# Fifth norm and router logits by groups inside the cross attention, and the expert tiles as a straight program

**Trace summary.** The page is one execution under the profiler, slowest core; times in us unless marked ns, Lnnn a source line. Parts: engine busy times, 40 slices in busy tenths (PEclk is TensorE's granted clock), DMA queues, the critical chain, the costliest instruction groups (busy, mean ns, idle before and its releaser), DMA issues. The chain is left out here.

```text
span 1845.3 us, 23736 instructions
## 1 busy us (share of the span) xinstructions
PE 1642.2 (89%) x8075; PEld 997.3 (54%) x8076; DVE 795.5 (43%) x1843; ACT 704.5 (38%) x1417; POOL 101.0 (5%) x150
## 2 busy tenths in 40 slices
PE   6877879999999999998889999999977998899960
PEld 5755645565555555555445455555545554566640
DVE  3566744147338239246344343333351421333336
ACT  1434431127436436535644545544442110222220
POOL 0000000000100100100100000000000240000015
PEclk9899889999999999999989999999995999999985
DMA  9311201400000000100000000000005621344323
GB/s 283 135 53 60 84 26 68 175 1 1 1 0 1 1 0 1 63 1 17 17 10 13 13 9 18 9 18 1 1 1 184 214 82 48 102 133 129 127 91 107
DMA packets 57694, 106.11 MB, mean 58 GB/s; under 512 B 6074, under 2 KB 36493, under 8 KB 57598
## 3 DMA queue, kind: packets, MB, share of 16 engines
q1 hardware_dynamic: 35518, 70.09, 11.5%
q10 hardware_dynamic: 19008, 27.40, 4.8%
q0 software_dynamic: 3072, 7.34, 1.3%
HBM read 87.77 MB, written 17.04 MB: 57 GB/s over the span
## 5 line engine op out<-in xcount | busy, mean ns | idle before, releaser
L986 PE MATMUL c_ring<-arena 128*128 128x448 f32 x1024 | 391.8, 541 | 3.4 <-DVE arena L1495 3.4
L986 PEld LDWEIGHTS c_ring<-arena 128*128 128x128 f32 x1024 | 192.1, 190 | 186.5 <-issue 179.0
L1757 DVE TENSOR_REDUCE arena<-d_sc_ps 112x2 f32<-112x974 f32 x64 | 75.0, 1172 | 191.2 <-PE d_sc_ps L1130 191.2
L1092 PE MATMUL c_ring<-arena 128*122 128x512 f32 x256 | 123.8, 611 | 5.0 <-ACT arena L1366 5.0
L1076 PE MATMUL c_ring<-arena 128*128 128x487 f32 x256 | 119.1, 594 | 1.7 <-ACT arena L1343 1.7
L1279 ACT ACTIVATE arena<-c_ring,ffn_scale 128x448 f32<-128x448 f32 x64 | 40.2, 633 | 205.4 <-PE c_ring L986 205.3
L972 PE MATMUL c_ring<-x_feat,arena 128*128 128x448 f32 x256 | 100.8, 553 | 0.7 <-PEq L396 0.7
L1393 ACT ACTIVATE arena<-d_sc_ps,arena 112x487 f32<-112x487 f32 x128 | 84.6, 671 | 3.4 <-DVE arena L1757 3.4
L2272 PE MATMUL t_y_ps<-f_weights,t_aT 128*128 (+1 forms) x264 | 67.0, 389 | 12.9 <-issue 10.1
L2343 DVE TENSOR_TENSOR x_feat<-t_gate_ps,t_b 128x352 f32<-128x352 f32 x44 | 23.1, 525 | 125.7 <-PE t_up_ps L2255 78.7
L1142 PEld LDWEIGHTS d_sc_ps<-ident,arena 112*122 112x122 f32 x512 | 50.5, 141 | 47.7 <-issue 47.4
(11 more groups left out here) (325 smaller groups left out, 2683.2 us busy)
## 6 DMA issues: line engine op xcount, KB each, us to landing
t_b<-in_ffn_b ACTq DMA_DIRECT2D x44, 352.0 KB, 3.5
f_weights<-in_ffn_w SPq DMA_DIRECT2D x18, 704.0 KB, 8.0
arena<-in_ctx_tok SPq DMA_DIRECT2D x32, 375.0 KB
arena<-in_ctx_feat SPq DMA_DIRECT2D x16, 375.0 KB, 3.1
d_qk<-in_ctx_tok SPq DMA_DIRECT2D x16, 375.0 KB
sorted_x<-d_qk SPq DMA_DIRECT2D x11, 512.0 KB, 6.1
t_x<-sorted_x ACTq DMA_DIRECT2D x44, 128.0 KB, 3.0
sorted_y<-t_ys ACTq DMA_DIRECT2D x44, 128.0 KB, 3.3
```

The costliest lines, as they stand in the source:

```text
L986: mm = nc.tensor.matmul(ring[:, at, 0:GN], weight[:, c, o * P:(o + 1) * P], src[:, c, :], start=(c == 0), stop=(c == HC - 1))
L1092: mm = nc.tensor.matmul(ring[0:JT, at, :], kvin[:, lane, c, j * JT:(j + 1) * JT], wkv[:, c, INNER:2 * INNER], start=(c == 0), stop=(c == C ...
L1757: nc.vector.tensor_reduce(mx[:, lane, 2 * p:2 * p + 2], sim_ps[0:T, :, 0:NJ], AX.X, ALU.max, negate=True).then_inc(e_maxed, 1)
```

**Timings so far.**

| what | us |
|---|---|
| median of 3 executions | 1845.13 (1841.63 to 1848.57) |
| the profiled execution, its own time | 1847.09 |
| its span in the profile | 1845.3 |
| PE (TensorE matmul) busy | 1642.2 (89%) |
| DVE (VectorE) busy | 795.5 (43%) |
| ACT (ScalarE) busy | 704.5 (38%) |
| POOL (GpSimd) busy | 101.0 (5%) |

**Task.**

```python
x = _layernorm(x + cross_attention(x, ctx))          # the fifth norm
logits = x @ gate_w + gate_b                         # 256 -> 16
probs = softmax(logits); top 2 experts per token, weighted by their probs
routed = sum over the two experts of w * ((silu(x @ w1[e] + b1[e]) * (x @ w3[e] + b3[e])) @ w2[e] + b2[e])
shared = (silu(x @ sw1 + sb1) * (x @ sw3 + sb3)) @ sw2 + sb2
out = _layernorm(x + routed + shared)
```

**Modification.** The block of the fifth norm goes. Its statistics, square root, normalisation and transposes, and the router's logits, are done by groups of four batches inside the loop of the cross attention, some steps after the group's last residual; the last group follows behind the loop. Logits are kept in an SBUF buffer. The gate's weights are fetched at the start of that block and the shared expert's weights behind the last context load, into the end of the arena, which now serves both parts of the kernel (34,816 columns instead of 30,592; some buffers move into it). The expert tiles are 43 instead of 44 and a straight program without a loop; loads and stores move from ScalarE's queue to SyncE's; inputs are four buffers deep, biases and outputs three; TensorE reads the expert's number once per tile instead of twice, and signals behind the gate's matmuls and again behind those of up.

```diff
+def last_norm_units(b):
+    units = []
+    if b >= 2 * GB - 1 and b % GB == GB - 1 and b < NB:
+        units += [(("L", half), b // GB - 1) for half in range(2)]
+    if b >= 2 * GB and b % GB == 0:
+        units += [("G", b // GB - 2)]
+    if b == NB + 1:
+        units += [(("L", half), G - 1) for half in range(2)] + [("G", G - 1)]
+    return units
...
+                def turn_last(n, half):
+                    at = cross_bank(("L", half), n)
+                    for i in range(2):
+                        b = n * GB + 2 * half + i
+                        pe.wait_ge(last_normed, b + 1)
+                        for c in range(C):
+                            mm = nc.tensor.transpose(ring[:, at, (2 * c + i) * T:(2 * c + i + 1) * T],
+                                                     k.x_tok[:, b, c * P:(c + 1) * P], k.ident[0:T, 0:T])
+                    mm.then_inc(e_filled, 1)
+
+                def gate_logits(n):
+                    at = cross_bank("G", n)
+                    pe.wait_ge(gate_loaded, 32)
+                    pe.wait_ge(e_emptied, kept_by_act[e_unit[("L", 1), n]])
+                    for i in range(GB):
+                        out, b = ring[0:T, at, i * E:(i + 1) * E], n * GB + i
+                        for c in range(C):
+                            nc.tensor.matmul(out, k.x_feat[:, c, b * T:(b + 1) * T], gate_w[:, c, :], start=(c == 0), stop=False)
+                        mm = nc.tensor.matmul(out, k.ones[0:1, 0:T], gate_b[:, :], start=False, stop=True)
+                    mm.then_inc(e_filled, 1)
...
+                    last_norm(b)
+                last_norm(NB + 1)
...
+                    if b > GB and b % GB == 1:
+                        root_last(b // GB - 1)
+                    last_norm(b)
+                root_last(G - 1)
+                last_norm(NB + 1)
...
-                dve.wait_ge(e_stats_counted, NB)
+                    if b > GB and b % GB == 1:
+                        centre_last(b // GB - 1)
+                    if b > GB and b % GB == 2:
+                        normalise_last(b // GB - 1)
+                centre_last(G - 1)
+                normalise_last(G - 1)
...
+                sp.wait_ge(joined, 2 * G)
+                load_shared_weights(k, sp, own_loaded)
+                sp.wait_ge(own_loaded, 16 * 7)
...
-TILES += TILES % 2
-SLOTS = TILES * P
+SLOTS = -(-TILES // 4) * 4 * P
...
+                for i in range(TILES + 7):
+                    if i < TILES:
+                        load(i)
+                    if 0 <= i - 2 < TILES:
+                        load_biases(i - 2)
+                    if 0 <= i - 7 < TILES:
+                        store(i - 7)
...
-                pipelined(pe, TILES, 4, body)
+                for i in range(1, TILES + 4):
+                    if i - 1 < TILES:
+                        turn_x(i - 1)
+                    if 0 <= i - 4 < TILES:
+                        turn_a(i - 4)
+                    if 0 <= i - 2 < TILES:
+                        project(i - 2)
+                    if 0 <= i - 4 < TILES:
+                        project_out(i - 4)
...
-            phase_layernorm(k, "ln4_", transpose=True, last=False)
```

More of the change, by code:

```diff
@@ L126, in phase_layernorm @@
[L126 to L187, removed]
@@ L190 @@
+E, INTER = 16, 352
+FC = [(0, 128), (128, 128), (256, INTER - 256)]
+WEXP = 2 * C * INTER + 3 * D
 G, GB = 4, NB // 4
@@ L276, in load_cross_weights, with shared_weights, load_shared_weights @@
     sp.dma_start(affine, k.dram["L1_xattn_affine"]).then_inc(loaded, 16)
+def shared_weights(k):
+    own = k.arena[:, (E - 2) * WEXP:E * WEXP].rearrange("p (e n) -> p e n", e=2)
+    return (own[:, :, 0:2 * C * INTER].rearrange("p e (w n) -> p e w n", w=2 * C),
+            own[:, :, 2 * C * INTER:WEXP].rearrange("p e (c n) -> p e c n", c=3))
+def load_shared_weights(k, sp, loaded):
+    w13, w2 = shared_weights(k)
+    for e in range(2):
+        sp.dma_start(w13[:, e, :, :], k.dram["ffn_w13"][E + e].rearrange("w (c p) n -> p (w c) n", p=P)).then_inc(loaded, 16)
+        sp.dma_start(w2[:, e, 0:2, :], k.dram["ffn_w2"][E + e, 0:2 * P].rearrange("(c p) n -> p c n", p=P)).then_inc(loaded, 16)
+        sp.dma_start(w2[0:INTER - 2 * P, e, 2, :], k.dram["ffn_w2"][E + e, 2 * P:INTER]).then_inc(loaded, 16)
+    sp.dma_start(k.sb13[:, :, :, :], k.dram["ffn_sb13"]).then_inc(loaded, 16)
 RING = FFN_RING
@@ L357, in phase_kernel_and_cluster_attention @@
         sig = spare(5916, KT, 2, KC, T)
+        low = spare(6744, T, 2, NK)
+        neg = spare(7494, T, 2, NK)
+        mask = spare(8244, T, 2, NK)
+        ez = spare(8994, T, NK)
+        hits = spare(9369, T, NK)
+        rank = spare(9744, T, NK)
+        wx = spare(10119, T, 2, D + 1)
+        cvec = spare(10633, T, D)
         qk_ps = k.ps(s, "qk_ps", [P, 512])
@@ L835, in phase_feed_forward_and_both_attentions, with in_arena @@
         work = k.sb(s, "d_work", [P, LANES * 3 * LANE])
+        def in_arena(at, rows, *shape):
+            one = k.arena[0:rows, at:at + math.prod(shape)]
+            names = "abcd"[:len(shape)]
+            return one.rearrange(f"p ({' '.join(names)}) -> p {' '.join(names)}", **dict(zip(names[1:], shape[1:])))
+        offset = in_arena(TABLES, P, 2 * J, T)
+        vb = in_arena(TABLES + 2 * J * T, T, GB, H, HW)
+        attn = in_arena(TABLES + 2 * J * T + GB * H * HW, T, GB, D)
         cols = work[:, 0:32].rearrange("p (a n) -> p a n", a=4)
@@ L876, in phase_feed_forward_and_both_attentions @@
         r = in_arena(W3 + 8192, T, 2, INNER)
-        rT = k.x_feat[:, 0, 0:8 * T].rearrange("p (a m t) -> p a m t", a=2, m=4)
-        oT = k.x_feat[:, 1, 0:8 * T].rearrange("p (a m t) -> p a m t", a=2, m=4)
+        rT = qk[:, 0:2, :].rearrange("p a (m t) -> p a m t", m=4)
+        oT = qk[:, 2:4, :].rearrange("p a (m t) -> p a m t", m=4)
+        own_w13, own_w2 = shared_weights(k)
+        last = k.sb(s, "e_last", [T, 7, GB])
+        gate_w = k.sb(s, "e_gate_w", [P, C, E])
+        gate_b = k.sb(s, "e_gate_b", [1, E])
         e_unit, kept_by_act, order = ring_units()
@@ L1163, in pair_mix, with last_norm @@
                     mm.then_inc(e_mixed, 1)
+                def turn_last(n, half):
[17 more added lines that the diff above has]
+                    mm.then_inc(e_filled, 1)
+                def last_norm(b):
+                    for name, n in last_norm_units(b):
+                        gate_logits(n) if name == "G" else turn_last(n, name[1])
                 def project(b, u):
@@ L1373, in keep_inverses, with keep_last, keep_logits, last_norm @@
                     nc.scalar.copy(rT[:, lane, :, :], ring[:, n % RING, 0:4 * T].rearrange("p (m t) -> p m t", m=4)).then_inc(e_emptied, 1)
+                def keep_last(n, half):
+                    at, b = e_unit[("L", half), n], n * GB + 2 * half
+                    act.wait_ge(e_filled, at + 1)
+                    nc.scalar.copy(k.x_feat[:, :, b * T:(b + 2) * T],
+                                   ring[:, at % RING, 0:2 * C * T].rearrange("p (c n) -> p c n", c=C)).then_inc(e_emptied, 1)
+                def keep_logits(n):
+                    at = e_unit["G", n]
+                    act.wait_ge(e_filled, at + 1)
+                    nc.scalar.copy(k.raw[:, n * GB:(n + 1) * GB, :],
+                                   ring[0:T, at % RING, 0:GB * E].rearrange("p (b e) -> p b e", b=GB)).then_inc(e_emptied, 1)
+                def last_norm(b):
+                    for name, n in last_norm_units(b):
+                        keep_logits(n) if name == "G" else keep_last(n, name[1])
+                def root_last(n):
+                    act.wait_ge(last_var, (n + 1) * 7)
+                    nc.scalar.activation(last[:, 5, :], last[:, 1, :], ACT.Sqrt).then_inc(last_rooted, 1)
                 def keep_half(b, p):
@@ L1792, in cross_residual, with centre_last, normalise_last @@
                     nc.vector.bn_stats(k.stats[:, b, :], k.x_tok[:, b, :]).then_inc(e_stats_counted, 1)
+                def centre_last(n):
+                    dve.wait_ge(e_stats_counted, (n + 1) * GB)
+                    if n:
+                        dve.wait_ge(last_normed, n * GB)
+                    moments(nc, dve, k.stats[:, n * GB:(n + 1) * GB, :], last[:, 0:2, :], last[:, 2:5, :], last_var, n * 7)
+                def normalise_last(n):
+                    dve.wait_ge(last_rooted, n + 1)
+                    nc.vector.reciprocal(last[:, 6, :], last[:, 5, :]).then_inc(last_inverted, 1)
+                    dve.wait_ge(last_inverted, n + 1)
+                    for i in range(GB):
+                        b = n * GB + i
+                        nc.vector.tensor_scalar(k.x_tok[:, b, :], k.x_tok[:, b, :], last[:, 0, i:i + 1], last[:, 6, i:i + 1],
+                                                ALU.subtract, ALU.mult).then_inc(last_normed, 1)
                 dve.wait_ge(k.ffn_loaded, 16 * 6)
@@ L1867, in phase_experts @@
         with ExitStack() as t:
-            weights = k.sb(t, "f_weights", [P, E, WEXP])
```

(73 more changed lines are left out.)

198 lines of the change are left out of this document (64 added, 134 removed).

**Forecast.** TensorE was taken to bound the kernel almost everywhere, so gains come only where it idles or runs slowly. 1845 us less 18 us (norm's move) and 24 us (expert tiles) gave 1803 us, range 1787 to 1822 us.

**Outcome.** The kernel now needs 2.7% less time.

The changed kernel takes 1795.06 us in the median (1792.54 to 1800.5, 4 runs) beside 1846.85 us (1841.63 to 1849.7) of the kernel before: a ratio of 0.9727, 95% interval 0.9692 to 0.9761. The profiled execution took 1792.54 us, its span is 1790.8 us, 54.5 us under the span before. From here on all spans and stretches are those of profiled executions.

A forecast was written before the change was run, and what follows sets the result against it.

The forecast's parts named there:

- the norm's move: Cross attention and its seam to the experts: about 28 us go, 10 us return inside cross attention, net gain 18 us.
- the tiles: Expert tiles: 44 in a loop, 213 us, become 43 in a straight program, 189 us; gain 24 us.
- the seam: Between cross attention and experts: TensorE idles 11.8 us before the logits; about 10 us was to stay after the change.
- eight batches at full cost: Inside cross attention, where TensorE was busy 37.0 of 40 us: the first two groups' moved work costs nearly all, 10 us.
- the third group falls where TensorE has room: Inside cross attention: the third group's moved work meets free TensorE time, so no cost for it entered the sum.
- the last group's norm and logits: Behind the cross attention, ahead of the shared expert: this work stays there, about 10 us as an estimate.
- square roots that hold up the exponentials: Cross attention: slower case, together with instruction-fetch stalls of about 1 us more per tile; some 1865 us, chance of slower 0.02.
- 1.2 us of TensorE's time a batch: Inside cross attention: four transposing instructions at 0.55 us plus logits at half of 1.34 us, per batch.
- the cost of the loop and of the second register load: Expert tiles: taken to explain why tile starts lie 4.31 us, then 5.38 us apart, 9.69 us a pair.
- the deeper prefetch: Start of the expert tiles: fetching inputs and biases further ahead may add a few us of gain, outside the sum.
- A gain of 0.45 us a tile: Expert tiles: 4.85 us a tile in the loop becomes about 4.4 us in the straight program.

**Why the prediction was right, and where its reasons were not.**

**The outcome.** 1803 us was forecast, 1787 to 1822; 1795.06 us was measured, ratio 0.9727 (0.9692 to 0.9761). The sum was 18 us from the norm's move and 24 us from the tiles. The norm's move gave 11 us and the tiles 36.7 us: the one term was 7 us too large, the other 13 us too small, and the total is nearer than its terms because these errors have opposite signs.

**The norm's move: right where the block stood, wrong inside the cross attention.** The forecast was that about 28 us go where the block of the norm, the seam and the logits stood, and that 10 us come back inside the cross attention: eight batches at full cost, while "the third group falls where TensorE has room". Measured from the last residual's statistics to the shared expert's first matmul, 48.2 us became 22.5 us, 25.7 us less. Of the two terms that were to stay there, the seam was forecast at 10 us and is 9.6 us; the last group's norm and logits were forecast at 10 us and take 12.5 us, the logits 1.35 us a batch at a granted clock of 0.50 (1.2 GHz) where the third group's took 0.78 us at the full clock. What came back inside the cross attention is 15.0 us, in traces of the same granted clock. The first two groups cost 9.1 us of it, near the forecast. The step that failed is the third group's, put at nothing: it cost 5.9 us, and 5.3 us of that lie where ScalarE loads two tables of 1.28 us each for its square root and back, TensorE waits 1.91 us for the exponentials behind them, and the granted clock is 0.50 afterwards. The prediction had named square roots that hold up the exponentials among the ways to end slower, but had no price for them in its sum. With the old tiles put back the kernel takes 1831.81 us, 0.9939 (0.9916 to 0.9961) of the kernel before: 11 us, 7 to 16, for the move alone.

The forecast also reckoned 1.2 us of TensorE's time a batch, with four transposes of 0.55 us together. A batch has two, 0.25 us, and its logits take 0.78 us: 1.03 us.

**The tiles: right in direction, wrong in reason, 13 us too small.** The step that failed is the reading of two tile starts, 4.31 and 5.38 us, with the words "the difference looks like the cost of the loop and of the second register load". The tiles written out without a loop, nothing else, went from 4.86 to 4.73 us a tile and the kernel to 0.9981 (0.9967 to 0.9995). With a second register read put back into the changed kernel a tile takes the same 4.21 us. And a loop with both reads and the right order of requests runs at 4.24 us a tile: that kernel takes 1812.19 us, 0.9825 (0.9802 to 0.9848). What the second read costs in the kernel before, where it stands behind late copies, was not tried by itself.

**The main cause of the tiles' gain, and so of the measured time, is when an input is asked for.** Of the 0.65 us a tile, taking the DMA issues off ScalarE gave 0.14, and then the order of requests alone 0.48. Two limits lay one behind the other. In the kernel before, three DMA issues stood in ScalarE's in-order queue between the silu of one tile and the copies of the next; the copies began 1.9 us after the silu, and TensorE idled 0.60 us ahead of the output matmuls in every other tile. No wait for an input shows there between 1600 and 1720 us. With those issues moved to SyncE, and only that, the copies began 0.4 to 0.6 us after the silu, that gap went, and yet a tile took 4.72 us instead of 4.86: the second limit came up. The request for the next input stood in the queue behind a request for biases that waits for the bias additions; with the tiles written out too, one such input came 0.43 us after TensorE wanted it. Asking for inputs ahead of that wait, with the same two buffers, brought a tile from 4.72 to 4.24 us with the loop and from 4.68 to 4.21 us without, and the kernel from 1838.96 to 1812.19 and from 1839.24 to 1816.10 us. The change does the same in its own way: four input buffers, requests of inputs ahead of those of biases that lie two tiles back, and all of them off ScalarE. In the changed kernel ScalarE's queue is no limit: with the issues put back on it a tile takes 4.24 us. Asking earlier in the kernel before, with its issues left on ScalarE, was not tried, so how much the first limit would have kept for itself stays open.

The Trainium skill, in "DMA: Bandwidth & Descriptors", section "Issuing engines are not separate DMA queues", says that issuing from several engines saves only the issuing sequencer's time, which is usually small beside the transfer. The rows agree that an issue is short, 0.34 to 0.36 us beside a median of 3.0 us from issue to landing of an input; what cost was where it stood in an engine's queue. The Trainium skill's "Advanced Engine Details and Errata", section "Control Flow Timing", gives about 51 ns for a branch and 108 ns for one with a comparison. The run with the loop and early inputs agrees that a turn is cheap: 0.03 us a tile more than without, 0.06 us for a turn of two.

**The aside that was the point.** The prediction gave the deeper prefetch "a few us at the start of the tiles". At the start 5.8 us were gained: before, the transposes of the fourth input waited 2.43 us for it, and the gate's four matmul instructions behind them took 2.33 us, which took 1.35 us in later tiles. The larger share was in the pace (24.6 us for 38 tiles), which the forecast put on the loop.

**What the sum owes to luck.** A gain of 0.45 us a tile was forecast by taking the shortest distance seen, 4.31 us, and adding a little. The shortest distance was a fair guess whatever lengthened the others, though not a bound: after the change every turn takes 4.21 us, 0.1 us less than the shortest before. And the 7 us that the norm's move fell short were covered by tiles that gained more than forecast. Against the 24 us forecast, the pace of the 38 tiles and the tile left out gave 29.5 us, the start and the end 7.1 us more.

**What to carry to other kernels.**

When short and long turns alternate in a loop, the shortest turn says roughly what can be had, but not what takes the rest: follow the inputs of the late matmul back, through the copies and the queue that issued their loads, before the loop is blamed. In an in-order queue a request that waits for compute holds back every request behind it, so the loads with the longest lead go first; a changed order did here, with two buffers, what four buffers do. When a step that removes a visible gap moves little, look in the new trace for the wait that took its place, and take both away. Work that makes ScalarE change its table costs least where TensorE has other work to do: here the same two loads cost TensorE nothing among projections, and 5.3 us in a stretch with gaps. And before two traces are subtracted, a stretch in which the kernels do not differ shows what two executions differ by: 5.6 us here.

**What the runs showed that was not expected.**

A loop of two tiles per turn, whose matmuls take their addresses from registers, ran almost as fast as the straight program: 4.24 us a tile beside 4.21.

A square root in the thinly filled end of the cross attention left TensorE's granted clock at 0.50 for some 8 us behind a wait of 1.91 us, in all five traces of kernels with the new norm.

Behind a late input TensorE lost about as much again: 0.43 us for the input, then 0.50 us of issue time ahead of the next projection's weight load. With inputs in time that second gap was absent, with the same program on TensorE. That the sequencer's register read, no longer hidden by queued work, makes it is argued from this and was not isolated.
